# First layer in five float32 passes with unsplit operands; all of ScalarE's banks summed on GpSimd

## The edit

The first layer's operands stay float32: one pass for each of the five slices, with the whole filter `w0` and the whole z, so the roundings and subtractions of z and of filter 0 go; the half slice keeps 96 rows, those past the first 32 with zero weights. All four planes have five A and three D banks. All five A banks go to `pools`; GpSimd adds a third sum (merge), and VectorE reduces eight units in each plane. ScalarE's reuse of `pools` waits for the merge two planes back. The first layer's passes stand at other banks.

```diff
-TAKES = ("ADAADADA", "ADAADADA", "ADAADADA", "ADADADAD")
+TAKES = ("ADAADADA",) * DC
...
-def fold_at(q, e):
-
-    return A_AT + (len(banks_of("A", q, e)) - POOLED) * HB
-
-
-def part_units(q, e):
-    return fold_at(q, e) + FOLD_UNITS
-
-
-UNITS_MAX = max(part_units(q, e) for q in range(QS) for e in range(DC))
+FOLD_AT = HB
+PART_UNITS = FOLD_AT + FOLD_UNITS
...
-ZH_AT = ((0, 7), (1, 4), (1, 7))
-MM_AT = ((1, 6), (2, 7), (3, 0))
+MM_AT = ((0, 7), (1, 5), (2, 0))
...
-POOL_STEPS = (("pair", 0), ("low", 0), ("fold", 0), ("low", 1), ("low", 2), ("pair", 1), ("fold", 1), ("pair", 2),
...
-        zh = sb("zh", [P, U0, COLS], F32R)
-        zl = sb("zl", [P, U0 - 1, COLS], F32R)
-        wh0 = sb("wh0", [P, U0, N], F32R)
-        wl0 = sb("wl0", [P, U0 - 1, N], F32R)
+        w0 = sb("w0", [P, U0, N])
+        folded_sum = sb("folded_sum", [P, HB, N])
...
-        parts = sb("parts", [P, DC, UNITS_MAX, N])
-        pools = sb("pools", [P, 2, 4 * HB, N])
+        parts = sb("parts", [P, DC, PART_UNITS, N])
+        pools = sb("pools", [P, 2, (POOLED + 1) * HB, N])
...
-            sp.dma_start(w0_raw[:, 0:U0 - 1, :], f0_hm[:, :, :]).then_inc(w0_loaded, NDMA)
-            sp.dma_start(w0_raw[0:3 * F, U0 - 1, :], f0_half[:, :]).then_inc(w0_loaded, NDMA)
+            sp.dma_start(w0[:, 0:U0 - 1, :], f0_hm[:, :, :]).then_inc(w0_loaded, NDMA)
+            sp.dma_start(w0[0:F, U0 - 1, :], f0_half[0:F, :]).then_inc(w0_loaded, NDMA)
...
-            def low_part(v, u):
-
-                js = slices(u)
-                pool.wait_ge(zh_made, NU * (v - 1) + u + 1)
-                if u == NU - 1:
-                    nc.gpsimd.tensor_tensor(zh[0:F, js, :], z[0:F, js, :], zh[0:F, js, :].bitcast(F32),
-                                            ALU.subtract).then_inc(zl_made, 1)
-                else:
...
-                nc.gpsimd.tensor_tensor(paired_sum[:, :, :], pools[:, e % 2, 0:n, :], pools[:, e % 2, n:, :],
+                nc.gpsimd.tensor_tensor(paired_sum[:, :, :], pools[:, e % 2, 0:n, :], pools[:, e % 2, n:2 * n, :],
                                         ALU.add).then_inc(paired, 1)
 
             def fold(q, e):
 
                 g, n = DC * q + e, FOLD_UNITS
                 pool.wait_ge(paired, g + 1)
+                if g:
+                    pool.wait_ge(merged, g)
+                nc.gpsimd.tensor_tensor(folded_sum[:, :, :], paired_sum[:, 0:n, :], paired_sum[:, n:, :],
+                                        ALU.add).then_inc(folded, 1)
+
+            def merge(q, e):
+
+                g = DC * q + e
+                pool.wait_ge(folded, g + 1)
+                pool.wait_ge(act_taken, banks_before("A", q, e) + POOLED + 1)
                 if g >= DC:
                     pool.wait_ge(reduced, g - DC + 1)
-                nc.gpsimd.tensor_tensor(parts[:, e, fold_at(q, e):part_units(q, e), :], paired_sum[:, 0:n, :],
-                                        paired_sum[:, n:, :], ALU.add).then_inc(folded, 1)
+                nc.gpsimd.tensor_tensor(parts[:, e, FOLD_AT:PART_UNITS, :], folded_sum[:, :, :],
+                                        pools[:, e % 2, POOLED * HB:, :], ALU.add).then_inc(merged, 1)
...
-                for what, r in FIRST_POOL_STEPS if q == 0 else POOL_STEPS:
-                    if (q, what, r) == (QS - 2, "pair", DC - 1):
+                for e in range(DC):
...
-                    if what == "pair":
-                        pair(q, r)
-                    elif what == "fold":
-                        fold(q, r)
-                    elif q < QS - 1:
-                        low_part(q + 1, r)
+                    pair(q, e)
+                    fold(q, e)
+                    merge(q, e)
...
             def take_bank(q, e, a):
 
                 g, own = DC * q + e, banks_of("A", q, e)
-                straight = POOLED if g < D - 1 else POOLED - 1
                 if a == 0 and g >= 2:
-                    act.wait_ge(paired, g - 1)
-                if a == straight and g >= DC:
-                    act.wait_ge(reduced, g - DC + 1)
+                    act.wait_ge(merged, g - 1)
                 number = banks_before("A", q, e) + a
                 act.wait_ge(act_filled, number + 1)
                 for i in range(HB):
                     h = HB * own[a] + i
-                    at = HB * (a if a < straight else a - 1) + i
-                    to = parts[:, e, A_AT + i, :] if a == straight else pools[:, e % 2, at, :]
                     x = h * D + DC * q + e
-                    ins = nc.scalar.activation(to, ps_a[number % A_RING][:, i * N:(i + 1) * N], ACT.Copy,
+                    ins = nc.scalar.activation(pools[:, e % 2, HB * a + i, :], ps_a[number % A_RING][:, i * N:(i + 1) * N], ACT.Copy,
                                                scale=rows[:, x:x + 1])
                 ins.then_inc(act_taken, 1)
 
-            def first_high(j):
+            def copy_z0(j):
 
                 part = rows_of_slice(j)
                 act.wait_ge(z0_turned, FIRST_ORDER.index(j) + 1)
-                nc.scalar.activation(zh[part, j, :], ps_z[j][part, :], ACT.Copy).then_inc(zh0_made, 1)
-
-            def high_part(v, u):
-
-                js, part = slices(u), rows_of(u)
-                act.wait_ge(z_made, NU * (v - 1) + u + 1)
-                if v == 1:
-                    act.wait_ge(first_done, 1)
-                else:
-                    act.wait_ge(unit_done, NU * (v - 2) + u + 1)
-                nc.scalar.activation(zh[part, js, :], z[part, js, :], ACT.Copy).then_inc(zh_made, 1)
+                nc.scalar.activation(z[part, j, :], ps_z[j][part, :], ACT.Copy).then_inc(z0_copied, 1)
...
-            act.wait_ge(w0_summed, 1)
-            nc.scalar.activation(wh0[:, 0:U0 - 1, :], w0_raw[:, 0:U0 - 1, :], ACT.Copy)
-            nc.scalar.activation(wh0[0:3 * F, U0 - 1, :], w0_raw[0:3 * F, U0 - 1, :], ACT.Copy).then_inc(wh0_made, 1)
...
-                dve.wait_ge(act_taken, banks_before("A", q, e + 1))
-                dve.wait_ge(folded, g + 1)
-                nc.vector.tensor_reduce(y1[:, e, :], parts[:, e, 0:part_units(q, e), :].rearrange("p u n -> p n u"),
+                dve.wait_ge(merged, g + 1)
+                nc.vector.tensor_reduce(y1[:, e, :], parts[:, e, 0:PART_UNITS, :].rearrange("p u n -> p n u"),
                                         AX.X, ALU.add).then_inc(reduced, 1)
...
-                    dve.wait_ge(zl_made, NU * (v - 2) + u + 1)
+                    dve.wait_ge(unit_done, NU * (v - 2) + u + 1)
+                elif u == 0:
+                    dve.wait_ge(first_done, 1)
...
-            dve.wait_ge(wh0_made, 1)
-            nc.vector.tensor_tensor(wl0[:, :, :], w0_raw[:, 0:U0 - 1, :], wh0[:, 0:U0 - 1, :].bitcast(F32),
-                                    ALU.subtract)
-            part = slice(2 * F, 3 * F)
-            nc.vector.tensor_tensor(wh0[part, U0 - 1, :], w0_raw[part, U0 - 1, :],
-                                    wh0[part, U0 - 1, :].bitcast(F32), ALU.subtract).then_inc(w0_ready, 1)
...
+            def slice_pass(j):
+
+                part = rows_of_slice(j)
+                return nc.tensor.matmul(ps_0[:, :], w0[part, j, :], z[part, j, :], start=j == 0, stop=j == U0 - 1)
+
             def first_unit(j):
 
-                pe.wait_ge(zh0_made, FIRST_ORDER.index(j) + 1)
-                nc.tensor.matmul(ps_0[:, :], wh0[:, j, :], zh[:, j, :], start=j == 0, stop=False)
-                nc.tensor.matmul(ps_0[:, :], wl0[:, j, :], zh[:, j, :], start=False, stop=False)
-
-            def first_unit_low(j):
-
-                pe.wait_ge(zl0_made, FIRST_ORDER.index(j) + 1)
-                return nc.tensor.matmul(ps_0[:, :], wh0[:, j, :], zl[:, j, :], start=False, stop=False)
-
-            def half_pass(start, stop):
-
-                return nc.tensor.matmul(ps_0[:, :], wh0[0:3 * F, U0 - 1, :], zh[0:3 * F, U0 - 1, :], start=start,
-                                        stop=stop)
+                pe.wait_ge(z0_copied, FIRST_ORDER.index(j) + 1)
+                return slice_pass(j)
 
             def unit(v, u):
 
                 if u == 0:
                     pe.wait_ge(acc0_made, v)
-                js = UNITS[u]
-                if u == NU - 1:
-                    pe.wait_ge(zl_made, NU * (v - 1) + u + 1)
-                    half_pass(False, True).then_inc(unit_done, 1)
-                    return
-                pe.wait_ge(zh_made, NU * (v - 1) + u + 1)
-                for j in js:
-                    nc.tensor.matmul(ps_0[:, :], wh0[:, j, :], zh[:, j, :], start=j == 0, stop=False)
-                    nc.tensor.matmul(ps_0[:, :], wl0[:, j, :], zh[:, j, :], start=False, stop=False)
-                pe.wait_ge(zl_made, NU * (v - 1) + u + 1)
-                for j in js:
-                    ins = nc.tensor.matmul(ps_0[:, :], wh0[:, j, :], zl[:, j, :], start=False, stop=False)
+                pe.wait_ge(z_made, NU * (v - 1) + u + 1)
+                for j in UNITS[u]:
+                    ins = slice_pass(j)
```

(108 more changed lines are left out.)

## The program it belongs to

```python
e = jnp.stack([tbl_0[ids[:, 0]], ...], axis=1)              # (1024, 32 fields, 32 d)
x0 = prev = e
for W in (filter_0, filter_1):                              # (1, 32*32, 128), (1, 32*128, 128)
    z = jnp.einsum('bhd,bmd->bhmd', x0, prev).reshape(b, h * m, d)
    prev = jax.nn.relu(jnp.einsum('bpd,pn->bnd', z, W[0]))
    outs.append(prev)
z = jnp.sum(jnp.concatenate(outs, axis=1), axis=-1)         # (1024, 256)
h = jnp.concatenate([z, dense_ctx], axis=1)
h = jnp.maximum(h @ W_top1 + b_top1, 0.0)
h = jnp.maximum(h @ W_top2 + b_top2, 0.0)
y = h @ W_top3
```

## Where the time went without the edit

| | |
|---|---|
| time, median of 3 | 316.58 us (315.73 to 316.76) |
| span of the profiled execution, slowest core | 314.8 us |
| spans of the 8 cores | 298.2 to 314.8 us |
| mean granted clock of the cores | 0.913 to 0.954 |
| busy: PE / DVE / ACT / POOL | 254.3 / 270.5 / 195.6 / 195.6 us |
| chain that ended last | DVE 54%, issue 16%, PE 11%, DMA 9% |
| first z product of step q = 1 (waits 10.59 us for its load) | starts at 68.11 us |

### Profiler output for the unedited kernel

How to read it: one execution, slowest core, us unless ns; L and a number is a source line. 1 busy time by engine, 2 the same in 40 slices (tenths; PEclk the granted TensorE clock), 3 DMA queues, 4 the chain that set the end, 5 groups by cost and what they waited for, 6 DMA issues and landing times.

```text
span 314.8 us, 3788 instructions; the slowest of 8 cores (298.2 to 314.8 us)
## 1 busy us (share of the span) xinstructions
PE 254.3 (81%) x1075; PEld 199.8 (63%) x1075; DVE 270.5 (86%) x439; ACT 195.6 (62%) x661; POOL 195.6 (62%) x118
## 2 busy tenths in 40 slices
PE   6644669919997989697969797979797969799937
PEld 5633658807875657465746576757675747588826
DVE  2526994239999999999999999999999999999981
ACT  1001435619777776867686767776777686789801
POOL 6770560409777685768576857685768576787900
PEclk9785568966999999999999997999799999999986
DMA  7990038827861282029102820282000000000000
GB/s 182 313 305 12 0 86 87 202 87 80 144 122 42 27 109 60 0 23 122 49 1 23 103 69 0 22 103 70 0 0 1 3 0 0 0 0 3 1 0 0
DMA packets 9495, 19.30 MB, mean 61 GB/s; under 512 B 1410, under 2 KB 2003, under 8 KB 9475
## 3 DMA queue, kind: packets, MB, share of 16 engines
q1 hardware_dynamic: 8961, 18.81, 31.0%
q0 software_dynamic: 512, 0.26, 0.6%
q10 hardware_dynamic: 2, 0.00, 0.0%
HBM read 18.02 MB, written 1.05 MB: 61 GB/s over the span
## 4 chain that ended last, share of the span: by engine, by line
DVE 54%; issue 16%; PE 11%; DMA 9%; another core or an unknown queue 3%; POOL 3%; SPq 2%; ACT 1%; DVEq 0%; POOLq 0%
DVE y L625 22%; DVE parts L612 17%; DMA xs<-x_dram 6%; DVE z L670 6%; DVE parts L602 5%; PE ps_a L898 3%; PE ps_d L898 2%; DMA xs<-in_ids_low 2%; PE ps_a L916 2%; DVE acc L686 2%; PE ps_d L904 1%; POOL zl L407 1%; SPq L333 1%; DVE acc L698 1%
## 5 line engine op out<-in xcount | busy, mean ns | idle before, releaser
L512 ACT ACTIVATE pools<-ps_a,rows 128x128 f32<-128x128 f32 x512 | 139.1, 402 | 18.7 <-PE ps_a L898 18.6
L423 POOL TENSOR_TENSOR paired_sum<-pools 128x1024 f32<-128x1024 f32 x31 | 74.4, 2401 | 38.5 <-ACT pools L512 37.9
L625 DVE TENSOR_REDUCE y<-parts 128x128 f32<-128x1536 f32 (+1 forms) x31 | 84.3, 2721 | 0.6 <-POOL parts L432 0.6
L612 DVE SCALAR_TENSOR_TENSOR parts<-ps_d,rows,parts 128x128 f32<-128x128 f32 x284 | 76.9, 341 | 2.0 <-PE ps_d L898 1.1
L898 PE MATMUL ps_d<-wh,yl 128*128 128x512 f32 x103 | 43.4, 421 | 21.4 <-DVE parts L602 18.0
L898 PE MATMUL ps_a<-wh,yh 128*128 128x512 f32 x153 | 60.3, 394 | 0.0
L898 PE MATMUL ps_a<-wl,yh 128*128 128x512 f32 x153 | 57.6, 395 | 0.0
L898 PE MATMUL ps_a<-wh,yl 128*128 128x512 f32 x153 | 56.6, 395 | 0.0
L670 DVE TENSOR_TENSOR z<-xs,xp 128x1024 f32<-128x1024 f32 (+1 forms) x21 | 43.3, 2061 | 10.6 <-DMA xs<-x_dram 10.6
L898 PE MATMUL ps_d<-wl,yh 128*128 128x512 f32 x103 | 42.9, 417 | 11.5 <-DVE parts L612 11.4
L407 POOL TENSOR_TENSOR zl<-z,zh 128x1024 fp32r<-128x1024 f32 x14 | 34.3, 2451 | 23.4 <-ACT zh L530 23.3
(11 more groups left out here) (103 smaller groups left out, 256.1 us busy)
## 6 DMA issues: line engine op xcount, KB each, us to landing
xs<-x_dram SPq DMA_DIRECT2D x28, 256.0 KB
parts<-in_filter SPq DMA_DIRECT2D x4, 512.0 KB
xp<-x_dram SPq DMA_DIRECT2D x7, 256.0 KB
looked<-in_small_tables SPq DMA_DIRECT2D x3, 480.0 KB
xs<-x_dram SPq DMA_DIRECT2D x7, 192.0 KB
x_dram<-xt SPq DMA_DIRECT2D x4, 256.0 KB, 5.4
w<-in_w_top SPq DMA_DIRECT2D x2, 512.0 KB, 7.6
xs<-in_ids_low SPq DMA_DIRECT2D x1, 576.0 KB
```

Source lines behind the costliest of these rows:

```text
L423: nc.gpsimd.tensor_tensor(paired_sum[:, :, :], pools[:, e % 2, 0:n, :], pools[:, e % 2, n:, :], ALU.add).then_inc(paired, 1)
L512: ins = nc.scalar.activation(to, ps_a[number % A_RING][:, i * N:(i + 1) * N], ACT.Copy, scale=rows[:, x:x + 1])
L612: ins = nc.vector.scalar_tensor_tensor(out=parts[:, e, i, :], in0=bank[:, i * N:(i + 1) * N], scalar=rows[:, x:x + 1], in1=parts[:, e, i, ...
L625: nc.vector.tensor_reduce(y1[:, e, :], parts[:, e, 0:part_units(q, e), :].rearrange("p u n -> p n u"), AX.X, ALU.add).then_inc(reduced, 1)
```

## Timing with the edit

The kernel now needs 7.2% less time.

The changed kernel takes 293.69 us (median of 5, 291.00 to 294.68) against 316.76 us (315.73 to 317.35): ratio 0.9276, 95% interval 0.9237 to 0.9315. The profiled execution has a span of 289.0 us on its slowest core, against 314.8 us. It is the one of 291.00 us, with mean granted clocks of 0.929 to 0.969; in each of the other four, two or four cores were at 0.86 to 0.87, and one of these was the slowest.

A forecast was written before the change was run, and what follows sets the result against it. VectorE was taken to set the pace, busy 31.50 of about 31.6 us per step. A gain of 24 us in the planes and about 1 us ahead gave 316.6 - 25 = 291.6 us; predicted 291, 8 in 10 between 284 and 299.

The forecast's parts named there:

- VectorE's new load: In each step of the planes, VectorE loses 1.1 us of accumulations and 2.8 us of reductions, 3.9 us together.
- the ReLUs stay: In each step, VectorE's ReLU work, like the z product and filter-2 banks, was taken as unchanged.
- 3.4 us kept per step: In each step of the planes, 3.4 us of VectorE's 3.9 us saving remain as gain.
- 0.5 us per step: In each step, stretches at a lower granted clock and the four planes' uneven load give back some 0.5 us.
- TensorE at 26.3 us per step: In each step, 96 rounded passes and five float32 ones (4.4 us) keep TensorE below VectorE's 27.7 us at full clock.
- Seven steps: From the first z product at 68 us to the planes' end: about seven equal steps, gaining 24 us.
- the 1 us from the filter split: Ahead of the first z product, VectorE loses the filter split between two picks, about 1 us.
- The other side: In the planes, float32 passes pull TensorE's clock below about 0.83, 31.7 us per step; kernel 320 us; slower given 0.04.

## Review

### Why the prediction was right, and which of its terms were not

A step here runs from one `yl` of VectorE (the low part of the next first layer's result) to the next; the kernel has six full ones. Step times and busy times are of the profiled executions.

**The main cause.** VectorE was busy 31.3 of each 31.4 us step, and the change took 4.6 us of that away: 0.95 us of accumulations, 2.7 us of reductions, 1.0 us of the ReLU sum over d. The step fell to 27.3 us, 24.3 us over the six full steps of the profile, of 25.8 us in all. With the pooling half of the change alone (balanced banks, third sum on GpSimd, first layer still in 13 rounded passes) the kernel took 301.24 us against 317.27 us, and the step 28.8 us. In that kernel GpSimd was busy 28.3 of 28.8 us and VectorE waited for it; freeing GpSimd of z's low parts gives the other 1.5 us per step. The other half alone (five float32 passes, at the banks where the kernel before had them) took 302.89 us against 317.22 us. It took no sums off VectorE, but GpSimd was busy for only some 16 us of a step, so VectorE's products and ReLU sum were shorter and its step 29.6 us. The gains of the halves, 16.0 and 14.3 us, overlap: with both, GpSimd is back at 21.9 us per step and the z products take 6.5 us, as in the kernel before.

**VectorE's new load.** The prediction summed it as 1.1 us for the bank and 2.8 us for the reductions, 3.9 us per step. The measured 0.95 and 2.7 agree. It said that the ReLUs stay, and here it missed: the ReLU sum over d fell from 1.65 to 0.68 us. This operation reads two SBUF operands, as the z products do, and is longer when GpSimd works beside it: before, it began while GpSimd made z's low part; after, it fell into a gap between two of GpSimd's sums, and the one in the last step that did not, behind a sum begun 0.2 us earlier, took 1.63 us. The Trainium skill, in "SBUF — State Buffer", section "Who interferes with whom", says that a VectorE instruction with two SBUF inputs and a GpSimd instruction that reads SBUF exclude each other, and that a reduction never takes part. The traces agree: the eight-unit reduction took 2.01 to 2.02 us in both kernels, a 128x1024 product 1.2 to 3.2 us.

**3.4 us kept per step.** Mis-sized: 4.1 us were kept, since 4.6 us came off VectorE and not 3.9. The prediction set 0.5 us per step aside for a lower granted clock and for uneven planes. About as much was lost, but to something else: VectorE idled 0.65 us per step instead of 0.1 us, waiting for banks that TensorE had to fill, at a granted clock of 1.00 from 90 to 230 us on all eight cores. In the kernel before, each core had at least one stretch of 20 us at 0.91 or 0.92, and its step was 31.4 us in these too. That this term came out near its size is luck.

**TensorE at 26.3 us per step.** Right in size, though its terms, 96 x 0.23 + 4.4, add up to 26.5. A float32 slice between rounded passes took 0.86 us, 4.3 us for five, against the predicted 4.4; with 0.227 us for a rounded pass the step's work is 96 x 0.227 + 4.3 = 26.1 us, an estimate. The Trainium skill, in "FP8 and Floating Point Precision", section "TensorE Precision Notes", says that true float32 is four passes through the array; 0.86 is 3.8 times the 0.227 us of a rounded pass, so the trace is near it. The prediction put this below VectorE's new 27.7 us; VectorE came down to 26.65 us, and TensorE, busy for 26.68, became the limit. The changed kernel with the fifth pass three banks later had steps of 26.48 us, TensorE and VectorE both busy for all but 0.1 us. With five rounded passes in place of the float32 ones (low parts left out) and the same late fifth pass, the steps were 24.77 us, with the same instructions on VectorE.

**Seven steps.** This is the term that failed most. The prediction counted the gain from the first z product at 68 us on, as seven equal steps. There were only six of them; on the slowest core the stretch ahead of them gained nothing: its `yl` came at 84.82 us against 84.68. After the wait for the x load TensorE ran at half the granted clock, where the first two slices took 3.5 us and not 1.9, and from 76.0 to 84.8 us VectorE was busy for 5.0 us of 8.8 and waited for TensorE. From the first z product to this `yl` it was 16.6 us on every core before; after, it was 14.0 to 16.7 us on seven cores and 17.4 us on the slowest, where this term was worst. After the last `yl` another 1.6 us were gained. Ahead of the first product, the 1 us from the filter split did come (the copy of the looked-up rows began at 33.24 us, not 34.35), but the load of x landed only 0.7 us earlier and what followed used that up. 7 x 3.4 + 1 = 25 us was forecast and 25.8 us measured in the profile, because too many steps and too little per step offset each other: that the sum came so close is luck.

**The other side.** The strongest rival was that denser float32 passes bring the granted clock below 0.83, so that TensorE needs 31.7 us per step and the kernel ends at 320 us. In the profiled execution of the changed kernel, 291.00 us, it did not occur: the clock of the steps was 1.00. In the other four timed executions, 293.17 to 294.68 us, something like it occurred on some cores: two or four of them had a mean granted clock of 0.86 to 0.87, and one of these was the slowest. These executions have no trace. The kernel with the fifth pass three banks later has one with two such cores: a clock of 0.81 through four steps, TensorE busy all the time, and steps of 30.46 us against 26.48 us on an undisturbed core. Against 316.76 us before, 291.00 us is 25.8 us less and the median of 293.69 us is 23.1 us less. The kernel before had such cores as well, at 0.80 to 0.85 in three executions of 317.9 to 318.1 us, its usual time; there the slowest core was another. What starts the low clock was not tried.

The danger from the opposite side was also real. In the changed kernel with five rounded passes TensorE had less to do, waited 3.1 us for the fifth product, ran at clock 0.50 for the next 3.3 us, and the kernel took 296.32 us; with the fifth pass three banks later the same work took 277.05 us. In the first layer's half of the change alone, a wait of 3.6 us did the same: 313.74 us, and 302.89 us with the passes at later banks. The changed kernel escapes this with waits of 0.55 to 0.95 us at that place: its longer float32 passes bring TensorE there late enough. Even this wait had a price: without it the step is 0.8 us shorter.

### What to carry to other kernels

When one engine is busy for the whole step, count what a change takes from it, but take out of its "busy" time what is waiting beside another engine; then look at which engine pays, because each half of this change alone ran into the next limit. Put a pass of TensorE behind the place where its operand is surely ready: the same work cost 19 us more when TensorE idled 3 us in one piece in each step, since it came back at half the clock. Count gains in the steps that are limited in the same way, and not in one that starts behind a load and at a low clock. And look at the clock of every core in every execution: once TensorE is the limit, two cores at a lower clock set the time of all.

### What the runs showed of the hardware that was not expected

- Less work on TensorE made the steps longer: five rounded passes instead of five float32 ones gave steps of 28.0 to 29.6 us against 27.3, and 296.32 us against 293.69, by a single wait of 3.1 us per step and a granted clock of 0.50 behind it.
- In the kernel with the first layer's half of the change alone, a z product of 128x1024 took 1.22 us when it began 0.04 us before GpSimd's pair sum, and the pair sum then 3.40 us; it took 3.07 us when it began 0.35 us after the pair sum, which then took 2.34 us. By an estimate from that kernel's second step, such collisions made up 4.2 us of a step of the kernel before, more than any single item that the change removed.
- In three of the experiments' profiles two cores of one die (4 and 5, or 0 and 1) ran at a granted clock of 0.81 for 100 us and more, while the others were not held there. In the float32 kernel with the late fifth pass TensorE did not wait in these stretches, and a step took 30.46 us. The Trainium skill, in "TensorE: Matmul & The Clock Gate", section "Seeing it yourself", describes a limit at 13/16 of the clock, 0.8125, for dense matmuls and says that it takes the whole die. The value agrees, the extent does not: in these profiles it was two cores of a die, in some executions only, and in the profiled execution of the changed kernel, with TensorE busy for 26.68 of 27.30 us, it was none.
- In the kernel before, cores at a low clock ended earlier: with a mean granted clock of 0.80 to 0.85 their spans were 288 to 295 us, in executions where the same cores had 0.92 or more, 300 to 308 us. No trace shows why.
